# Other places for the first maxima and for some thirty steps of a two-block attention kernel

**Profile.** One profiled execution on the slowest core, in us unless ns is written; L12 is line 12 of the kernel. 1 busy time (PEld: TensorE's weight loads), 2 busy tenths in 40 slices (PEclk: granted clock), 3 DMA queues, 4 the chain that ended last, 5 costly groups with the idle time before them and its releaser, 6 DMA issues.

```text
span 853.1 us, 24589 instructions
## 1 busy us (share of the span) xinstructions
PE 771.5 (90%) x10074; PEld 404.1 (47%) x10074; DVE 588.9 (69%) x1227; ACT 528.6 (62%) x1069; POOL 265.7 (31%) x295
## 2 busy tenths in 40 slices
PE   8779999889898888989999999989899998999996
PEld 6434444444343334444444444445445565555554
DVE  7676776658777776676767676767438657777772
ACT  4236666646555666767676666767766655656654
POOL 6653565652344211131221122131414312111111
PEclk9969999989899999999999999999999999999999
DMA  6552434333334121111111111110333333444410
GB/s 140 147 151 75 131 106 114 80 116 85 99 95 122 38 66 37 36 42 37 37 45 48 49 47 51 37 26 19 86 87 100 92 99 110 130 119 126 134 33 16
DMA packets 65771, 68.40 MB, mean 80 GB/s; under 512 B 16088, under 2 KB 59740, under 8 KB 63932
## 3 DMA queue, kind: packets, MB, share of 16 engines
q1 hardware_dynamic: 64988, 66.04, 28.0%
q10 hardware_dynamic: 672, 0.80, 0.3%
HBM read 46.61 MB, written 19.78 MB: 78 GB/s over the span
## 4 chain that ended last, share of the span: by engine, by line
PE 66%; DVE 19%; ACT 8%; issue 5%; POOL 1%; DMA 0%; ACTq 0%; DVEq 0%; POOLq 0%
PE misc L886 26%; PE o_bank L1138 14%; PE mx_bank L1082 11%; DVE neg_max L1376 10%; PE st_bank L1113 9%; ACT probs L1297 3%; DVE rest L1352 2%; PE misc L897 1%; ACT hT L1192 1%; PE misc L1149 1%; PE misc L1060 1%; PE misc L1061 1%; DVE x_sb L1358 1%; PE misc L1094 1%; DVE ctx_sb L1438 1%
## 5 line engine op out<-in xcount | busy, mean ns | idle before, releaser
L1376 DVE TENSOR_REDUCE neg_max<-mx_bank 128x1 f32<-128x512 f32 (+3 forms) x640 | 412.2, 683 | 166.1 <-PE mx_bank L1082 165.1
L1297 ACT ACTIVATE probs<-st_bank 128x512 f32<-128x512 f32 (+1 forms) x672 | 357.2, 570 | 176.0 <-PE st_bank L1113 174.1
L1082 PE MATMUL mx_bank<-k_rows,q_rows 48*128 48x256 bf16 (+2 forms) x768 | 180.5, 346 | 29.6 <-DVE neg_max L1376 25.5
L1138 PE MATMUL o_bank<-probs,v_rows 128*32 128x256 f32 (+2 forms) x2688 | 177.4, 380 | 1.1 <-ACT probs L1297 1.0
L1113 PE MATMUL st_bank<-q_rows,k_rows 64*128 64x256 bf16 (+1 forms) x1216 | 150.2, 278 | 12.1 <-ACT probs L1297 10.8
L1082 PEld LDWEIGHTS mx_bank<-k_rows,q_rows 48*128 48x128 bf16 (+1 forms) x768 | 49.8, 95 | 122.2 <-DVE neg_max L1376 90.4
L1113 PEld LDWEIGHTS st_bank<-q_rows,k_rows 64*128 64x128 bf16 (+1 forms) x1216 | 58.6, 98 | 101.1 <-issue 49.5
L1138 PEld LDWEIGHTS o_bank<-probs,v_rows 128*32 128x32 f32 (+1 forms) x2688 | 74.9, 111 | 61.3 <-issue 29.0
L886 PE MATMUL misc<-hT,w_ff 128*32 128x256 f32 x1280 | 77.4, 381 | 3.2 <-ACT hT L1192 3.2
L1510 POOL TENSOR_TENSOR ff_buf<-ff_buf 128x1280 f32<-128x1280 f32 x8 | 23.2, 2898 | 120.7 <-DVE ff_buf L1367 120.7
L886 PEld LDWEIGHTS misc<-hT,w_ff 128*32 128x32 f32 x1280 | 39.6, 110 | 31.0 <-ACT hT L1192 5.2
(11 more groups left out here) (132 smaller groups left out, 960.1 us busy)
## 6 DMA issues: line engine op xcount, KB each, us to landing
ctx_scr<-ff_buf SPq DMA_DIRECT2D x16, 384.0 KB, 3.6
k_rows<-ctx_scr SPq DMA_DIRECT2D x16, 240.0 KB
k_rows<-ctx_scr SPq DMA_DIRECT2D x24, 160.0 KB
kc_rows<-xT_scr SPq DMA_DIRECT2D x48, 80.0 KB
k_rows<-ctx_scr SPq DMA_DIRECT2D x8, 480.0 KB
qk_parts<-cakv_scr SPq DMA_DIRECT2D x8, 480.0 KB, 4.1
qk_scr<-qk_parts SPq DMA_DIRECT2D x16, 192.0 KB, 3.0
k_rows<-ctx_scr SPq DMA_DIRECT2D x8, 320.0 KB
```

The costliest lines, as they stand in the source:

```text
L1082: last = nc.tensor.matmul(mx_bank[no % MX_BANKS][0:n_q, r * f.nk:(r + 1) * f.nk], q_of(f, b)[row:row + f.rows, slot, q0:q0 + n_q], k_of(f, ...
L1138: last = nc.tensor.matmul(o_bank[HW * k:HW * (k + 1), half_of * f.nq:(half_of + 1) * f.nq], v_tile(f, b, kt, ks, GH * g + k), probs[0:ks, ...
L1297: nc.scalar.activation(probs[:, u % P_RING, k, 0:2 * f.nq], bank[:, 0:2 * f.nq], ACT.Exp, scale=f.scale).then_inc(exp_done, 1)
L1376: nc.vector.tensor_reduce(neg_max[c % 2][0:f.n_q, col:col + f.per_bank], mx_bank[no % MX_BANKS][0:f.n_q, 0:f.per_bank * f.nk].rearrange("p ...
```

**Old kernel.**

| what | value |
|---|---|
| time, median of 3 runs | 857.45 us (857.33 to 863.43) |
| profiled execution, its own time | 854.92 us |
| span of the profile | 853.1 us |
| TensorE matmul busy | 771.5 us (90%) |
| VectorE busy | 588.9 us (69%) |
| ScalarE busy | 528.6 us (62%) |
| GpSimd busy | 265.7 us (31%) |
| mean granted TensorE clock | 0.977 of full |
| chain that ended last | TensorE 66%, VectorE 19%, ScalarE 8%, issue 5% |

**Computes.**

```python
# block 0: 20 heads of 8
h1 = ln(x);  x = attn(h1, h1, q1, k1, v1) @ o1_w + o1_b + x        # self
h2 = ln(x);  x = attn(h2, context, q2, k2, v2) @ o2_w + o2_b + x   # cross
h3 = ln(x);  a, g = split(h3 @ ff_w1 + ff_b1)
x = (a * gelu(g)) @ ff_w2 + ff_b2 + x
# block 1: 8 heads of 20; enc = context[:, :508], ca = context[:, 508:]
hs = mha(x @ Wq, enc @ Wk, enc @ Wv)                               # text
c1 = mha((ca^T @ Wq_ca)[indices], x, x)                            # cam
c2 = mha(c1 @ Wq, ca @ Wk_ca, ca @ Wv_ca)                          # cam2
out = (hs + c2) @ Wout + b_out + x
```

**Patch.** A third of the numbers of the table of places change, most by half a slot to two slots. Twelve are new: the steps behind the maxima of the first three chunks (self stage, batch 0) have places of their own. The loads of the four biases count on a semaphore of their own, `w_bias`, which GpSimd waits for ahead of its first bias; before it waited for all 13 late loads of weights (`w_rest`). The wait of those loads for cleared buffers names three buffers instead of one. No operation, shape or buffer changes. TensorE still waits for all that is left in `w_rest`.

```diff
--- before.py
+++ after.py
@@ -114,11 +114,11 @@
     "MT_pe": 2.5,
     "MT_act": 3.5,
     "MD_sp": 3.5,
-    "ln": 5,
+    "ln": 4.5,
     "rstd": 4,
-    "norm": 3,
+    "norm": 3.5,
     "bias": 10.5,
-    "lnT": 1,
+    "lnT": 0.8,
     "hi": 1.5,
     "rest": 2.3,
     "low": 3,
@@ -127,22 +127,22 @@
     "qk0": 3.2,
     "qk1": 5.4,
     "v": 8.3,
-    "rows_self": 37,
+    "rows_self": 37.2,
     "rows_self_by": 1.2,
     "self": 54.8,
     "kctx": 12.5,
-    "kctx_by": 2.8,
+    "kctx_by": 4.8,
     "camq": 2.3,
     "cakv": 5.5,
-    "rows_cross": 56,
+    "rows_cross": 57,
     "rows_cross0": 39,
     "rows_cross_by": 2,
-    "vctx": 12,
+    "vctx": 12.2,
     "vctx_by": 3.8,
     "outT": 6.5,
     "out": 9.2,
     "lnT1": 15.5,
-    "q": 19.8,
+    "q": 18.8,
     "outTc": 6.5,
     "outc": 8.7,
     "lnT2": 15,
@@ -151,7 +151,7 @@
     "ffa": 25.4,
     "ffa_by": -0.99,
     "gelu": 24.3,
-    "gate": 31,
+    "gate": 32,
     "ff2": 34.5,
     "ff2_by": 1,
     "xT": 40.3,
@@ -160,38 +160,38 @@
     "rows_text0": 28.5,
     "rows_text1": 20.8,
     "rows_text2": 20.9,
-    "loadkv": 3.5,
-    "cv": 13.5,
+    "loadkv": 2,
+    "cv": 11.5,
     "vtext": 3,
-    "vtext_by": 2,
+    "vtext_by": 2.5,
     "cam2T": 14.6,
     "cam2q": 16,
     "cam2_0": 19,
     "cam2_1": 20.7,
     "cam2_2": 22.2,
     "cam2_3": 22.7,
-    "cam2_4": 23.7,
+    "cam2_4": 22.2,
     "cam2_5": 26.3,
     "hsumT": 8.3,
     "fin": 11.7,
-    "rows_act": -27,
+    "rows_act": -28.5,
     "self_0": -40.5,
     "self_1": -33.2,
     "qk0_0": 3.4,
     "qk1_0": 5.4,
-    "v_0": 9.3,
+    "v_0": 7.8,
     "qk0_1": 3.2,
-    "qk1_1": 5.4,
+    "qk1_1": 0.4,
     "v_1": 9.3,
     "rows_0": -28.4,
     "rows_1": -15,
     "rows_by_0": 0.3,
     "kctx_0": 12,
     "kctx_by_0": 8.6,
-    "camq_0": 2.1,
+    "camq_0": 3.1,
     "cakv_0": 9,
-    "vctx_0": 22,
-    "context_0": -32.8,
+    "vctx_0": 23.5,
+    "context_0": -33,
     "context_1": 10,
     "context_2": 30,
     "context_3": 50,
@@ -199,27 +199,27 @@
     "context_5": 90,
     "context_6": 110,
     "context_7": 130,
-    "ident_bf": -21,
+    "ident_bf": -19,
     "lay_ctx": -36,
-    "lay_late": -28.5,
+    "lay_late": -28.3,
     "weights_0": -40,
     "weights_1": -4,
     "vones_0": -38,
     "vones_1": -29.8,
-    "kones_0": -61,
+    "kones_0": -61.2,
     "kones_1": -41,
     "kones_2": -16,
     "mx_early_0": 0,
-    "mx_early_1": 0,
+    "mx_early_1": 3,
     "mx_early_2": 0,
     "mx_step_0": 0.8,
     "mx_step_1": 0.8,
-    "mx_step_2": 1,
+    "mx_step_2": 0.5,
     "clear_hT0": -60,
     "clear_qk": -59.99,
     "clear_v1": -59.98,
     "clear_kctx": -44,
-    "clear_cakv": -44.1,
+    "clear_cakv": -43.9,
     "clear_ctxT0": -44.8,
     "clear_hT1": -43.7,
     "clear_q2": -38.1,
@@ -231,26 +231,38 @@
     "clear_ctxT1": -28,
     "clear_v2": -31.7,
     "clear_Wv": -35.8,
-    "clear_hT2": -30.7,
+    "clear_hT2": -29.2,
     "clear_ctxT2": -30.6,
     "clear_oT0": -60.5,
-    "clear_oT1": -24.9,
-    "warm_0": -60,
+    "clear_oT1": -27.9,
+    "warm_0": -62,
     "warm_1": -59,
     "warm_2": -58,
     "warm_3": -57,
-    "warm_4": -38,
+    "warm_4": -33,
     "warm_5": -35,
     "warm_6": -33,
-    "warm_7": -30,
-    "warm_8": -28,
+    "warm_7": -31,
+    "warm_8": -36,
     "warm_9": -25,
     "warm_10": -22,
     "warm_11": -20,
-    "warm_12": -18,
+    "warm_12": -13,
     "warm_13": -16,
     "warm_14": -14,
     "warm_15": -10,
+    "NM_dve_0": 1,
+    "MT_pe_0": 1.4,
+    "MT_act_0": 5,
+    "MD_sp_0": 4.2,
+    "NM_dve_1": 1.6,
+    "MT_pe_1": 4.5,
+    "MT_act_1": 3.5,
+    "MD_sp_1": 3.5,
+    "NM_dve_2": 1.6,
+    "MT_pe_2": 2.5,
+    "MT_act_2": 3.5,
+    "MD_sp_2": -1.5,
 }
 WARM = 16
 FIRST_CHUNKS = ((0,), (1, 2), (3, 4))
@@ -376,10 +388,11 @@
                 at = since + steps[c] * (j - j % f.tiles) + AT["mx"]
                 self.pe.append((at, ("MX", *key)))
                 self.dve.append((at + AT["mx_read"] + 0.3 * (j % f.tiles), ("MX", *key)))
-            self.dve.append((end + AT["NM_dve"], ("NM", c)))
-            self.pe.append((end + AT["MT_pe"], ("MT", c)))
-            self.act.append((end + AT["MT_act"], ("MT", c)))
-            self.sp.append((end + AT["MD_sp"], ("MD", c)))
+            own = f"_{c}" if c < len(FIRST_CHUNKS) else ""
+            self.dve.append((end + AT["NM_dve" + own], ("NM", c)))
+            self.pe.append((end + AT["MT_pe" + own], ("MT", c)))
+            self.act.append((end + AT["MT_act" + own], ("MT", c)))
+            self.sp.append((end + AT["MD_sp" + own], ("MD", c)))
 
     def norm(self, k, b, at):
         self.dve.append((at - AT["ln"], ("ln", k, b)))
@@ -572,7 +585,7 @@
         q_scr, qt_scr, xT_scr, camq_scr = scratch("q_scr", D, N), scratch("qt_scr", D, N), scratch("xT_scr", D, N), scratch("camq_scr", D, NQA)
         cakv_scr = [nc.dram_tensor(f"cakv_scr_{b}", [CA, 2 * D], F32, kind="Internal").ap() for b in range(B)]
 
-        w_first, w_ctx, w_in, w_rest = (sem(n) for n in ("w_first", "w_ctx", "w_in", "w_rest"))
+        w_first, w_ctx, w_in, w_bias, w_rest = (sem(n) for n in ("w_first", "w_ctx", "w_in", "w_bias", "w_rest"))
         laid, laid_ctx, laid_late, cleared = (sem(n) for n in ("laid", "laid_ctx", "laid_late", "cleared"))
         pool_ready, ident_ready, v_ready, v_text = sem("pool_ready"), sem("ident_ready"), sem("v_ready"), sem("v_text")
         x_in = [sem(f"x_in{b}") for b in range(B)]
@@ -742,7 +755,7 @@
                 k_to = k_of(f, b)[:, 0:slots, :].rearrange("p j t -> p (j t)")
                 queue.dma_start(k_to[start:start + copies * f.dh, :], k_src).then_inc(done, 16)
 
-        N_FIRST, N_CTX, N_LATE, N_REST = 1 + 2 + 3, 3 + 2, 4 + 2, 4 + 2 + 3 + 4
+        N_FIRST, N_CTX, N_LATE, N_BIAS, N_REST = 1 + 2 + 3, 3 + 2, 4 + 2, 4, 2 + 3 + 4
         LAID, LAID_CTX, LAID_LATE = 4, 3, 2 * 2
 
         block = stack.enter_context(nc.Block())
@@ -776,9 +789,9 @@
                 name, args = step[0], step[1:]
                 if name == "weights":
                     if args[0] == 0:
-                        sp.wait_ge(cleared, CLEARED_NO["Wout"])
+                        sp.wait_ge(cleared, max(CLEARED_NO[n] for n in ("o1", "o2", "Wout")))
                         for n, src in (("o1", "o1_b"), ("o2", "o2_b"), ("ff2", "ff_b2"), ("out", "b_out")):
-                            sp.dma_start(biases[n][:, :], w[src].rearrange("(o n) -> o n", o=1).broadcast_to([128, D])).then_inc(w_rest, 16)
+                            sp.dma_start(biases[n][:, :], w[src].rearrange("(o n) -> o n", o=1).broadcast_to([128, D])).then_inc(w_bias, 16)
                         for n in ("v2", "Wv"):
                             sp.dma_start(thin[n][0:CD, :], w[n]).then_inc(w_rest, 16)
                         for n in ("o1", "o2", "Wout"):
@@ -1482,7 +1495,7 @@
                 elif name == "bias":
                     k, b = args
                     if not late:
-                        pool.wait_ge(w_rest, 16 * N_REST)
+                        pool.wait_ge(w_bias, 16 * N_BIAS)
                         late = True
                     pool.wait_ge(norm_done, norm_no[args] + 1)
                     bias = biases[("o1", "o2", "ff2")[k]]
```

**Forecast.** It took VectorE's maxima to bound the start of attention and TensorE, with holes, the later self stage. From 857.5 us it took 3 at the start and 2 in the self stage: 852.5 us, range 843 to 860.

**Outcome.** The edit saved 1.2% of the run time.

The kernel went from 858.27 to 849.48 us (medians of four runs each, 857.33 to 863.43 and 845.63 to 851.90), a ratio of 0.9884 with a 95% interval of 0.9845 to 0.9923. Of the table of places 32 numbers differ, a fifth and not a third of them, and 12 are new.

A forecast was written before the change was run, and what follows sets the result against it.

The forecast's parts named there:

- 3 us at the start: Start: first two chunks' maxima three slots earlier, where VectorE has room, return 2 us of clock, 1 us of idle TensorE.
- 2 us in the self stage: Self stage: later kctx steps and earlier q spread what collides in 25.4 us of idle TensorE; 2 us back.
- The way I named to the other side: Start: third chunk's maxima hold TensorE, their store blocks row loads; low clock 8 us longer, 862 us; no separate chance.
- Gate, cv, cam2 and the like: The rest of the changed places (gate, cv, cam2 and so on): taken as 0.
- The semaphore: Biases' own semaphore: gives 0, as GpSimd's first bias addition waited only 0.18 us, and for its own rstd.

The follow-up runs named there:

- 13 changed places that serve every batch: Kernel before with only ln, norm, lnT, rows_self, kctx_by, rows_cross, vctx, q, gate, loadkv, cv, vtext_by, cam2_4 changed: 839.71 us, ratio 0.9772.
- the five late places: Kernel before with only gate, loadkv, cv, vtext_by and cam2_4 changed: 857.29 us, ratio 0.9983.

**Why the prediction was right or wrong.**

The predicted time, 852.5 us with 843 to 860, held the measured 849.48, and the direction was right; the chances had 0.64 on within 1% and 0.26 on what came, a gain just over 1%. That the number came so close is luck: of its two gains, 3 us at the start and 2 us in the self stage, the first was a loss, the second too small, and the rest of the change, put at 0, brought several us; these errors partly cancelled.

**Main cause.** The gain comes from the 13 changed places that serve every batch. Put into the kernel before by themselves they bring it to 839.7 us, 18.7 us less. The rest of the change, the start's places, takes 9.8 us of that back, and by itself makes the kernel slower, 863.8 us. The net is the measured 8.8 us. Between the profiles of before and after the start is 7.82 us longer, the self stage with the first cross batch 7.46 shorter, the other cross batches 2.73 and the last stage 2.96 shorter.

**The start: 3 us gained, predicted; a loss, measured.** The step was that the maxima, put earlier, move into free time of VectorE and bring back 2 us of clock and 1 us of idle TensorE. They were not three slots earlier, as I took it from `mx_early_1`: the third chunk's maxima had pushed them forward already, the new number moves them 0.6 slots further, and in VectorE's order none of them moves by more than one step. And I looked only at the stretch from 52 to 64 us and not at what moved ahead of it. With the second projection of batch 1 five slots earlier (`qk1_1`), VectorE stood 2.83 us waiting for its copy, ahead of a row of memsets, and the subtraction that TensorE needed came at 28.22 us instead of 24.13. Two memsets that stood elsewhere before, of `hT` (at 14.06 us) and `oT` (at 26.89), were ahead of it too, 0.48 us each. TensorE waited 4.17 us, where its wait for a subtraction before was 2.08. VectorE's timeline and windows of the kernel before:

```profile
24.13 0.69 DVE L1352 TENSOR_TENSOR rest<-misc,qk_parts 128x512 f32<-128x512 f32 x1
```

```profile
24.00:30.00 6.00, 5.98 (x64) 3.42 (x57) 2.73 (x10) 1.62 (x4) 4.45 (x6) 1.00 0.73 208
40.00:50.00 10.00, 8.94 (x102) 4.22 (x92) 6.83 (x13) 1.90 (x5) 6.38 (x8) 0.83 0.68 188
```

and windows of the kernel after:

```profile
24.00:30.00 6.00, 1.83 (x6) 0.75 (x4) 5.12 (x12) 1.77 (x5) 1.01 (x2) 0.92 0.57 164
40.00:50.00 10.00, 8.03 (x55) 2.91 (x56) 4.62 (x8) 1.31 (x3) 2.95 (x3) 0.66 0.34 99
```

TensorE was busy 4.15 us less between 24 and 30 us, and the granted clock was lower from there to 50 us: 0.92, 0.88 and 0.66 in the stretches 24 to 30, 30 to 40 and 40 to 50 us, where it had been 1.00, 1.00 and 0.83. All that lies ahead of the stretch that I had looked at. Over the start it fell from 0.92 to 0.86, and the first batch ended at 88.14 us instead of 80.32; 5.33 of those 7.82 us are the same 666 matmuls at a lower clock. With the projection's place alone put back the kernel took 845.5 us, 3.9 less by the medians, though the runs of the two overlap; in the profile its start was 2.66 us shorter. The other 5.8 us of the start's cost were not taken apart. The way I named to the other side, a low clock that lasts longer at the start, did happen there, though not shown to come from the third chunk's maxima; the self stage outweighed it.

**The self stage: 2 us, predicted; the place of the gain was right, the size too small.** The term counted only idle TensorE that `kctx_by` and `q` would give back. In the profiles the stretch from the end of the first self batch to the end of the first cross batch fell by 7.46 us, and 5.50 of it was TensorE busy time on the same 2630 matmuls: with fewer holes the clock stayed at 0.99 of full instead of 0.96. Some of it can be chance: with only the five late places changed, and so the same order up to the text stage, this stretch took 3.7 us more than before. But the 13 places alone gave it 237.34 us, close to after's 236.51, while the four kernels that kept the old `kctx_by`, `q`, `ln` and `norm` had 243.95 or more. The fifth self batch shows it. Windows of the kernel before, then after, over that batch:

```profile
166.37:201.78 35.41, 29.24 (x364) 14.53 (x361) 22.48 (x48) 19.33 (x41) 14.84 (x19) 0.90 0.31 87
```

```profile
172.77:203.46 30.69, 27.21 (x362) 13.26 (x358) 21.89 (x46) 19.43 (x41) 15.04 (x20) 1.00 0.35 100
```

Of the 4.72 us, 2.03 are TensorE busy and 2.69 idle. The holes before were two waits of 1.98 and 1.97 us for VectorE's subtractions. VectorE's order in that batch, in the timeline of the kernel before and then after:

```profile
179.22 0.33 DVE L1339 BATCH_NORM_STATS2 stats<-x_sb 128x6 f32<-128x160 f32 x1
...
180.17 0.69 DVE L1352 TENSOR_TENSOR rest<-misc,qk_parts 128x512 f32<-128x512 f32 x1
```

```profile
184.48 0.68 DVE L1365 TENSOR_TENSOR rest<-misc,qk_parts 128x512 f32<-128x512 f32 x1
185.08 0.32 DVE L1352 BATCH_NORM_STATS2 stats<-x_sb 128x6 f32<-128x160 f32 x1
```

The statistics, half a slot later (`ln`), stand behind the subtraction now. The context's projections stand further apart (`kctx_by`), and of the two waits for a subtraction one of 1.44 us is left. What the clock did, in windows of the kernel before and then of the kernel after at the same distance from the end of the fourth batch:

```profile
176.00:182.00 6.00, 4.02 (x72) 2.25 (x68) 4.19 (x12) 2.08 (x4) 2.77 (x4) 1.00 0.38 118
182.00:188.00 6.00, 3.82 (x42) 1.82 (x34) 3.19 (x6) 2.41 (x6) 5.34 (x7) 0.82 0.00 1
188.00:194.00 6.00, 5.34 (x59) 2.72 (x58) 2.00 (x5) 2.27 (x5) 2.37 (x4) 0.61 0.80 216
```

```profile
182.40:188.40 6.00, 4.56 (x76) 2.42 (x76) 5.01 (x12) 2.46 (x5) 2.83 (x4) 1.00 0.36 118
188.40:194.40 6.00, 5.55 (x91) 2.99 (x86) 3.39 (x7) 3.24 (x9) 5.76 (x9) 1.00 0.30 81
194.40:200.40 6.00, 5.71 (x62) 2.49 (x58) 4.68 (x8) 4.85 (x10) 1.85 (x3) 1.00 0.43 120
```

Before, TensorE was busy 7.84 us of the first 12, and the granted clock fell to 0.82 and 0.61. After, it was busy 10.11 of 12, and the clock stayed. I had credited `kctx_by` and `q` alone: those two gave 3.1 us (855.3 against 858.4), and in their profile this stretch was 2.24 us shorter, near the 2 us of the term. The places of the norm (`ln`, `norm`, `lnT`), which I passed over, gave 5.7 (852.7), but not here: in their profile this stretch was only 0.26 us shorter, the start 3.74 and the seven cross batches behind it 2.19. So neither set alone brings the self stage's 7.46 us; only the 13 places together did (6.63).

**Gate, cv, cam2 and the like: 0, predicted.** The term was put at 0 without a reason, and in the profiles of before and after the cross batches behind the first took 2.73 us less and the last stage 2.96. By themselves the five late places measured 857.3 against 858.4 us, an interval that includes no change. One thing there is plain in the traces: a cast of VectorE that took 1.39 us beside a GpSimd multiply took 0.22 with the multiply ahead of it, and the second text batch fell from 25.26 to 22.30 us, of which this is a part. The Trainium skill, "Trainium Architecture — The Big Picture", section "What this means for kernel authors", says that VectorE and GpSimd share a pair of ports of SBUF under an exclusive lock; the trace agrees with it, 1.39 against 0.22 us, though it doesn't show the lock itself. The copy of the turned norm one exponential earlier (`lnT`) shortens a cross batch by 0.4 us, 46.36 to 45.99 with that place alone; the kernel's time did not show it (859.3 against 859.2 us).

**The semaphore: 0, predicted.** GpSimd's first addition of a bias waited 0.18 us before, for its own `rstd`, and for nothing after. The traces agree; it was not run alone.

**What stays open.** The parts measured by themselves bring 5.7 (norm), 3.1 (`kctx_by`, `q`) and 1.1 us (late), 9.9 together, where the 13 places bring 18.7. Either `rows_self`, `rows_cross` and `vctx`, which were never run alone, hold the rest, or the parts don't add. That they don't add is suggested by `kctx_by`: 0.5 us put in alone, 7.0 us taken out of the whole change, though the noise leaves up to 5.4 us for it alone, and two of the ten runs without it were as fast as the whole change. I take the clock for the reason, but that is argued, not shown. That holes in TensorE's work lower the clock is read from which comes first in the traces; no run changed the one and kept all else.

**What to carry to other kernels.**

When only the order of work changes, cut both traces at the same piece of work and compare TensorE's busy time there: with equal matmul counts, that busy time followed the granted clock in all eleven kernels here, and the rest is waiting. Count a hole of TensorE by what it does to the clock behind it too, not only by its own length. Test the parts of a bundle of small moves separately: here one part was worth 18.7 us and the other took half of it back. And before pricing a moved place, work out the order that it gives: a number that grew by 3 moved its steps by 0.6 slots.

**What the runs showed of the hardware.**

The same 2630 matmuls kept TensorE busy between 208.25 and 219.48 us in eleven kernels that differ only in order, at granted clocks of 1.00 to 0.94 of full (2.4 GHz; the other level is 1.2). The last 52 matmuls took 3.88 us of busy time in one profile and 6.18 in the other, at 0.91 and 0.62. Executions of one and the same kernel spread likewise: from 845.63 us at a clock of 0.989 to 851.90 at 0.977. Two kernels with the same order up to the text stage had 243.97 and 247.66 us for the self stage, at 0.96 and 0.94, and their fifth self batch took 35.41 us at 0.90 and 38.47 at 0.82 with the same two waits of 1.98 and 1.97 us ahead. So a difference of up to 4 us between single profiles of this kernel says nothing by itself, not even over a like stretch; medians of several runs do.
